# Graph attention masks: one AND for two source tiles, six mask buffers in three pairs, weighted features kept in the space of the head sums

**Profiler page.** How to read it: one execution, slowest core, us unless ns; L and a number is a source line. 1 busy time by engine, 2 the same in 40 slices (tenths; PEclk the granted TensorE clock), 3 DMA queues, 4 the chain that set the end, 5 groups by cost and what they waited for, 6 DMA issues and landing times.

```text
span 1147.9 us, 38720 instructions
## 1 busy us (share of the span) xinstructions
PE 836.7 (73%) x16892; PEld 761.1 (66%) x16892; DVE 1018.1 (89%) x1120; ACT 960.7 (84%) x510; POOL 88.3 (8%) x270
## 2 busy tenths in 40 slices
PE   3767766466677666776666665777389999999996
PEld 3667655266677666776666655767368787887784
DVE  5999997689999999999999999999977676779897
ACT  3777775399999999999999997999468687887885
POOL 0444442000000000000000004010000000000000
PEclk8888897678788897888989977988779999999998
DMA  8999992310100202002020020010000000000001
GB/s 264 405 403 417 406 413 87 106 76 3 75 3 3 77 3 75 3 3 77 2 76 3 3 76 3 8 39 3 2 1 1 1 1 1 1 1 1 1 5 33
DMA packets 21859, 90.59 MB, mean 79 GB/s; under 512 B 11232, under 2 KB 11488, under 8 KB 12512
## 3 DMA queue, kind: packets, MB, share of 16 engines
q1 hardware_dynamic: 20832, 88.35, 19.9%
q10 hardware_dynamic: 896, 0.20, 0.1%
HBM read 86.31 MB, written 2.23 MB: 77 GB/s over the span
## 4 chain that ended last, share of the span: by engine, by line
DVE 38%; PE 24%; issue 15%; ACT 12%; DMA 9%; DVEq 1%; ACTq 0%; POOL 0%; SPq 0%; POOLq 0%
PE bank L774 16%; DVE big L989 11%; DVE big L980 10%; DMA big<-in_adj_dram 8%; ACT big L581 6%; ACT low L581 4%; DVE big L859 4%; DVE ring L1084 3%; PE bank L737 2%; PE bank L788 2%; DVE low L959 1%; DVE low L980 1%; PE bank L785 1%; DVE low L968 1%; PE bank L719 1%
## 5 line engine op out<-in xcount | busy, mean ns | idle before, releaser
L581 ACT ACTIVATE big<-big,low 128x4096 fp8e4<-128x4096 f32 x108 | 394.7, 3696 | 12.3 <-PE bank L737 8.5
L737 PE MATMUL bank<-low,big 128*128 128x54 bf16 x6656 | 241.4, 197 | 151.3 <-DVE big L980 150.2
L737 PEld LDWEIGHTS bank<-low,big 128*128 128x128 fp8e4 x6656 | 222.3, 103 | 159.2 <-issue 159.0
L980 DVE TENSOR_TENSOR big<-big,adj 128x1024 int32<-128x1024 int32 x208 | 253.9, 1244 | 6.9 <-ACT big L581 4.4
L774 PE MATMUL bank<-ring,rhs 128*128 128x512 f32 x1024 | 249.6, 399 | 7.9 <-DVE ring L1084 6.9
L604 ACT ACTIVATE ring<-adj 128x2048 fp32r<-128x2048 fp8e4 x112 | 209.6, 1910 | 41.4 <-PE bank L774 41.3
L989 DVE TENSOR_SCALAR big<-big,low 128x4096 uint8<-128x4096 f32 x100 | 234.4, 2344 | 0.7 <-DVE low L1006 0.5
L774 PEld LDWEIGHTS bank<-ring,rhs 128*128 128x128 f32 x1024 | 190.9, 190 | 53.8 <-DVE ring L1084 13.5
L1084 DVE CAST ring<-adj 128x2048 fp32r<-128x2048 fp8e4 x144 | 173.9, 1223 | 40.3 <-PE bank L774 39.5
L581 ACT ACTIVATE low<-big,low 128x4096 fp8e4<-128x4096 f32 x48 | 177.3, 3694 | 0.0
L745 PE MATMUL bank<-low,adj 128*128 128x54 bf16 x4096 | 173.1, 198 | 0.0
(11 more groups left out here) (134 smaller groups left out, 482.7 us busy)
## 6 DMA issues: line engine op xcount, KB each, us to landing
big<-in_adj_dram SPq DMA_DIRECT2D x64, 1024.0 KB, 7.0
big<-scratch_rows SPq DMA_DIRECT2D x7, 2048.0 KB, 8.0
big<-scratch_rows SPq DMA_DIRECT2D x4, 512.0 KB, 4.1
feat<-in_x_dram SPq DMA_DIRECT2D x2, 512.0 KB, 5.6
scratch_x<-big SPq DMA_DIRECT2D x4, 256.0 KB, 3.3
big<-scratch_x SPq DMA_DIRECT2D x1, 1024.0 KB, 5.2
out_dram<-feat SPq DMA_DIRECT2D x8, 128.0 KB, 2.0
scratch_rows<-big SPq DMA_DIRECT2D x8, 16.0 KB
```

Source lines behind the costliest of these rows:

```text
L581: nc.scalar.activation(mask[k % RING].bitcast(FP8), s_row[e], ACT.Sigmoid, bias=k_cur[:, k:k + 1], scale=STEP, saturate=False).then_inc(cm ...
L737: last = nc.tensor.matmul(bank[SUM_BANKS[e][it // PER_BANK]][:, c0:c0 + C3], m8[:, it * P:(it + 1) * P], g[:, jt, e, :, :].rearrange("p q ...
L980: v.tensor_tensor(m32, m32, a32, ALU.bitwise_and).then_inc(mask_ready, 1)
```

**Old kernel.**

| | us |
|---|---|
| median of three runs | 1149.88 (1145.32 to 1150.02) |
| the profiled execution's own time | 1149.66 |
| its span in the profile | 1147.9 |
| DVE busy in the span | 1018.1 (89%) |
| ACT busy | 960.7 (84%) |
| PE matmul busy | 836.7 (73%) |

**Computes.**

```python
def _L1_gnn_ref(X, A, W, att_self, att_neigh, bias):
    feats = (X @ W).reshape(-1, H, D)                     # H = 8, D = 8
    a_self = jnp.einsum('nhd,hd->nh', feats, att_self)
    a_neigh = jnp.einsum('nhd,hd->nh', feats, att_neigh)
    scores = a_self.T[:, :, None] + a_neigh.T[:, None, :]
    scores = jax.nn.leaky_relu(scores, negative_slope=0.2)
    scores = scores + (-10000000000.0 * (1.0 - A))[None, :, :]
    attn = jax.nn.softmax(scores, axis=-1)
    out = jnp.einsum('hij,jhd->ihd', attn, feats) + bias[None, :, :]
    return jax.nn.relu(out.reshape(-1, H * D))

x = _layernorm(x + _L0_gnn_ref(x, adj, L0_gnn_W, L0_gnn_b), axis=-1)
x = _layernorm(x + _L1_gnn_ref(x, adj, L1_gnn_W, ...), axis=-1)
x = _layernorm(x + _L2_gnn_ref(x, adj, L2_gnn_weight), axis=-1)   # Chebyshev, K = 4
x = _layernorm(x + _L3_gnn_ref(0, x, adj), axis=-1)
```

**Change tried.** Two masks that lie next to each other in SBUF are ANDed by one DVE operation of 128x2048 int32, against two neighbouring adjacency tiles, at every second step. The ring has six buffers, in three such pairs; TensorE waits for a mask at every second step and still frees each buffer by itself. The room for the sixth buffer comes from g_val, the weighted features of the next pair of heads, which now lie in the space of the head sums r_h (between the last reading of the sums at step 8 and their next writing after step 32, ahead of which DVE waits for the last cast), and from the tile `moved` of the later layers. Several small tiles of the first and last layers are placed elsewhere.

```diff
--- before.py
+++ after.py
@@ -33,7 +33,7 @@
 STEP = float(2.0 ** 60)
 SLOPE = 0.2
 EPS = 1e-5
-RING = 5
+RING = 6
 DVE_SHARE = 25, 64
 
 
@@ -111,7 +111,7 @@
         epsc = sb("epsc", [P, 1])
 
 
-        sizes = [2 * T * C3, 2 * T * C, 2 * T * (D + 1), 4 * T * H, 2 * T * H, 4 * T, T * H, N // 4, 2 * T * C]
+        sizes = [2 * T * C3, 2 * T * C, 2 * T * (D + 1), 4 * T * H, 2 * T * H, 4 * T, T * H, 2 * N // 4, 2 * F]
         starts = [sum(sizes[:m]) for m in range(len(sizes))]
         with nc.sbuf_tensor("big", [P, 3 * N], F32) as big, nc.sbuf_tensor("low", [P, sum(sizes)], F32) as low:
             pass
@@ -124,8 +124,8 @@
         cols = low_part[5].rearrange("p (m k) -> p m k", m=2)
         n_cur, k_cur = cols[:, 0, :], cols[:, 1, :]
         den = low_part[6].rearrange("p (t h) -> p t h", t=T)
-        mask_4 = low_part[7]
-        g_val = low_part[8].rearrange("p (t e c) -> p t e c", t=T, e=2)
+        more_masks = low_part[7].rearrange("p (r n) -> p r n", r=2)
+        g_val = low_part[1].rearrange("p (t e c) -> p t e c", t=T, e=2)
 
 
         SLOTS = 5
@@ -133,7 +133,7 @@
         b_2 = sb("b_2", [P, T, F])
         rhs = sb("rhs", [P, T, 2, F], F32R)
         x2_tr = sb("x2_tr", [P, TP * P])
-        moved = sb("moved", [P, 2, 512])
+        moved = low_part[7][:, 0:1024].rearrange("p (a n) -> p a n", a=2)
 
         bank = [ctx.enter_context(nc.psum_tensor(f"bank{b}", [P, 512], F32)) for b in range(8)]
 
@@ -152,7 +152,8 @@
         x1_tr = big[:, 2 * N:2 * N + TP * P]
         s_rows = big[0:2 * H, 2 * N + TP * P:2 * N + 2 * TP * P].rearrange("p (b c) -> p b c", c=4 * P)
         s_row = [big[:, 0:N], big[:, N:2 * N]]
-        mask = [big[:, 2 * N + N // 4 * r:2 * N + N // 4 * (r + 1)] for r in range(4)] + [mask_4[:, :]]
+        masks = [big[:, 2 * N:2 * N + N // 2], big[:, 2 * N + N // 2:3 * N], low_part[7]]
+        mask = [two[:, N // 4 * r:N // 4 * (r + 1)] for two in masks for r in range(2)]
         g = aux[:, 0:T * C3].bitcast(BF16).rearrange("p (t e q c) -> p t e q c", t=T, e=2, q=3)
         g_next = aux[:, T * C3:2 * T * C3].bitcast(BF16).rearrange("p (t e q c) -> p t e q c", t=T, e=2, q=3)
         TF = T * F
@@ -163,11 +164,11 @@
         w1_d = early[:, 2 * F:2 * F + 2 * FN].rearrange("p (e n) -> p e n", e=2)
         ws_d = early[:, 2 * F + 2 * FN:2 * F + 2 * FN + 2 * H].rearrange("p (e h) -> p e h", e=2)
 
-        w2_d = low_part[8][:, 0:K * 2 * F].rearrange("p (k o) -> p k o", k=K)
-        fold = low_part[8][:, K * 2 * F:K * 2 * F + 2 * F].rearrange("p (m f) -> p m f", m=2)
+        w2_d = low_part[4][:, 0:K * 2 * F].rearrange("p (k o) -> p k o", k=K)
+        fold = low_part[8].rearrange("p (m f) -> p m f", m=2)
         scratch = big[:, T * F:2 * T * F].rearrange("p (t f) -> p t f", f=F)
-        prod = low[:, starts[8] - 12 * F:starts[8] - 8 * F].rearrange("p (a f) -> p a f", f=F)
-        square_4 = low[:, starts[8] - 8 * F:starts[8]].rearrange("p (a f) -> p a f", f=F)
+        prod = low_part[7][:, 1024:1024 + 4 * F].rearrange("p (a f) -> p a f", f=F)
+        square_4 = low_part[7][:, 1024 + 4 * F:1024 + 12 * F].rearrange("p (a f) -> p a f", f=F)
 
         x_loaded = [sem("x0_loaded"), sem("x1_loaded")]
         w_loaded = sem("w_loaded")
@@ -460,7 +461,8 @@
             pool.wait_ge(nmax_part, 1)
             nc.gpsimd.partition_all_reduce(nmax[:, 1, :], nmax[:, 0, :], P, RMAX).then_inc(nmax_ready, 1)
 
-            pool.wait_ge(g_loaded, PAIRS)
+            pool.wait_ge(cols_ready, PAIRS)
+            pool.wait_ge(cmp_act, sum(not on_dve(k) for k in range(STEPS)) * (PAIRS - 1) + 1)
             nc.gpsimd.memset(w2_d, 0.0).then_inc(w2_zeroed, 1)
 
             pool.wait_ge(den_inverted, 1)
@@ -486,7 +488,7 @@
             act.dma_start(b0_b[:, :], b0.rearrange("(a n) -> a n", a=1).to_broadcast([P, F])).then_inc(w_loaded, 16)
             act.dma_start(b1_b[:, :], bias1.rearrange("h d -> (h d)").rearrange("(a n) -> a n", a=1).to_broadcast([P, F])).then_inc(w_loaded, 16)
             for m, att in enumerate((att_self, att_neigh)):
-                act.dma_start(g_val[:, 0:4, :, :].rearrange("p t e c -> p (t e c)")[:, m * F:(m + 1) * F],
+                act.dma_start(low_part[2][:, m * F:(m + 1) * F],
                               att.rearrange("h d -> (h d)").rearrange("(a n) -> a n", a=1).to_broadcast([P, F])).then_inc(w_loaded, 16)
 
             act.sem_inc(w_issued, 1)
@@ -726,7 +728,8 @@
                 pe.wait_ge(g_loaded, pr + 1)
                 for k in range(STEPS):
                     e, jt, t = k // T, k % T, k // 2
-                    pe.wait_ge(mask_ready, STEPS * pr + k + 1)
+                    if k % 2 == 0:
+                        pe.wait_ge(mask_ready, STEPS // 2 * pr + k // 2 + 1)
                     pe.sem_inc(pe_passed, 1)
                     m8 = mask[k % RING].bitcast(FP8)
                     for it in range(T):
@@ -825,11 +828,11 @@
 
 
             dve.wait_ge(w_loaded, 16 * 8)
-            att_b = g_val[:, 0:4, :, :].rearrange("p t e c -> p (t e c)")
+            att_b = low_part[2]
             for m in range(2):
                 for e in range(2):
                     rows = slice(e * F, (e + 1) * F)
-                    tmp = g_val[rows, 4:6, :, :].rearrange("p t e c -> p (t e c)")[:, 0:F]
+                    tmp = low_part[2][rows, 2 * F:3 * F]
                     chain.do(v.tensor_tensor(tmp, w1_d[rows, e, 0:F], att_b[rows, m * F:(m + 1) * F], ALU.mult))
                     chain.do(v.tensor_reduce(w1_d[rows, e, F + m * H:F + (m + 1) * H],
                                              tmp.rearrange("p (h d) -> p h d", d=D), AX_X, ALU.add))
@@ -971,12 +974,10 @@
 
             def conj(pr, k):
 
-                if mine_of[k]:
-                    dve.wait_ge(cmp_dve, nd * pr + sum(mine_of[:k + 1]))
-                else:
-                    dve.wait_ge(cmp_act, na * pr + (k + 1 - sum(mine_of[:k + 1])))
-                m32 = mask[k % RING].bitcast(I32)
-                a32 = adj8[:, k % T, :].bitcast(I32)
+                dve.wait_ge(cmp_dve, nd * pr + sum(mine_of[:k + 2]))
+                dve.wait_ge(cmp_act, na * pr + (k + 2 - sum(mine_of[:k + 2])))
+                m32 = masks[k % RING // 2].bitcast(I32)
+                a32 = adj8[:, k % T:k % T + 2, :].rearrange("p a n -> p (a n)").bitcast(I32)
                 v.tensor_tensor(m32, m32, a32, ALU.bitwise_and).then_inc(mask_ready, 1)
 
             first = mine_of.index(True)
@@ -1015,8 +1016,8 @@
                 for k in range(k0, k1):
                     if k < STEPS and mine_of[k] and k not in done:
                         compare(pr, k)
-                    if k >= 1:
-                        conj(pr, k - 1)
+                    if k >= 2 and k % 2 == 0:
+                        conj(pr, k - 2)
                     if also is not None:
                         also(k)
                     if k in (T, STEPS):
@@ -1045,6 +1046,8 @@
                         fm = fac[:, m, :, bass.ds((pr + 1) * 2, 2)]
                         v.tensor_tensor(g_val[:, :, :, o:o + D], fh, fm.unsqueeze(3).to_broadcast([P, T, 2, D]), ALU.mult).then_inc(g_left, 1)
                         v.tensor_copy(g_val[:, :, :, o + D], fm).then_inc(g_left, 1)
+                if k == T:
+                    dve.wait_ge(g_made, pr + 1)
                 if k in (21, 27):
                     q = (k - 21) // 6
                     dve.wait_ge(g_cast, 2 * pr + q + 1)
```

**After the run.** The kernel now needs 0.87% more time.

| | before | after |
|---|---|---|
| median | 1149.60 us (6 runs) | 1159.36 us (6 runs, 1155.90 to 1160.68) |
| span of the profiled execution | 1147.9 us | 1157.7 us |
| ratio, 95% interval | | 1.0087 (1.0069 to 1.0105) |

What follows compares the result with a forecast made beforehand. The prediction took DVE and ACT, both nearly full in the attention stage, as the bound. 8 us of DVE saved, less 1 us at each of three pair changes and 1 us for the tail, gave about 4 to 5 us: 1145 us, range 1139 to 1155.

Steps and rivals of the forecast that it cites:

- The merged ANDs save 8 us of DVE: Attention stage, DVE: 0.06 to 0.07 us saved per merged pair, 128 of them: 8 us, 2 us per pair of heads.
- ACT's floor is 2.5 us under today's pace of 147 us: Attention stage: 39 masks and three casts take ACT near 144.5 of 147 us per pair of heads, a floor about 2.5 us lower.
- 1 us for each change of pair: At three changes of pair of heads, DVE's first compare directly follows the AND that PE must first use: 1 us lost each.
- 1 us for the tail: At the end of the attention stage, 1 us lost, counted against the saving.
- Coarser release makes ACT wait in every pair, near 1157 us: Rival: ACT waits for buffers in every pair of heads, 2 to 3 us above the saving; slower by over 0.5% got 0.17.

**Why the prediction was wrong.**

The forecast was 1145 us (range 1139 to 1155), faster by 4 to 5 us; the kernel took 1159.36 us, 0.87% slower (0.69 to 1.05%).

**The step that failed.** The forecast was a sum: 8 us of saved DVE work, less 4 us of new waits (1 us at each of three changes of pair of heads and 1 us in the tail). The saving was real but was worth nothing, as ACT sets the pace. The new waits were put at 4 us, and at nothing inside a pair; they are the term that was far too small, and the attention stage became 11.8 us longer. (A pair of heads is 64 steps with one mask each; the masks lie in a ring of buffers, five before, six with the change.)

**The main cause.** An AND over two masks gives TensorE both at once, the first up to a step later than before, and TensorE frees the buffers later. DVE, which runs its program in order, then stands at the places where it needs TensorE's sums or buffers (17.8 us in sum, 2.1 before), its next AND is late, and ACT, which sets the pace of the stage, stands for buffers 16.3 us, 8.5 before. With 1.6 us turned into 4.25 us at the very end, that is 7.8 + 2.7 = 10.5 us of the 11.8 us by which the stage grew. In seven of eight kernels, those before and after the change among them, the stage, less ACT's waits for buffers and DVE's last wait, is the same, 586.0 to 587.3 us. With all ANDs single again and nothing else changed, the kernel took 1144.9 us, 0.9961 of the one before: the merging alone costs 1.26%, and hid a gain.

**"The merged ANDs save 8 us of DVE": right, in size too.** From start to start a merged AND takes 2.20 us in place of 2.26, and DVE's busy time fell from 1018.1 to 1010.4 us. The Trainium skill, Advanced Engine Details and Errata, section The Read-Write Bubble, says that VectorE exposes the memory's latency between instructions; the trace agrees in kind, with 0.06 us of busy time left out per AND merged away (7.7 us over 128).

**"ACT's floor is 2.5 us under today's pace of 147 us": wrong, and it made the saving look usable.** 147 us was the width of the window that I read, not the length of a pair of heads. From one start of a pair to the next (DVE's short copy, at 375.39, 521.20 and 667.08 us before) it is 145.8 us. With single ANDs in six buffers ACT has no wait for TensorE in the middle pairs, and a pair takes 145.3 us. There were 0.5 us per middle pair to win, not 2.5, and the sixth buffer alone wins them; with the change the two middle pairs took 148.3 and 148.1 us. This is ACT in the kernel with single ANDs in six buffers, with only its own short gaps at the start of a pair and none ahead of the masks that follow:

```profile
517.68 0.26 ACT L579 ACTIVATE low<-low 128x64 f32 x1 [0.54 <-ACT big L589]
518.28 10.91 ACT L589 ACTIVATE big<-big,low 128x4096 fp8e4<-128x4096 f32 x3 [0.34 <-ACT low L579]
529.10 3.69 ACT L589 ACTIVATE low<-big,low 128x4096 fp8e4<-128x4096 f32 x1
```

DVE's saved time had no use: with the masks at the readings ANDed singly, the sums of the first head read one step later and the other 30 of 32 ANDs merged, it comes back as DVE waiting for ACT, 11.0 us against 5.1 us with single ANDs. Giving DVE more than 25 of the 64 comparisons, so that ACT has fewer, wasn't tried.

**"1 us for each change of pair": right in kind.** DVE's first compare there waited 1.05, 1.05 and 1.80 us, 0.2 before. **"1 us for the tail": too small, and most of the miss goes with the clock.** It was 2.7 us more. TensorE has two masks left after the last AND. It had stood 1.97 us and did them at a granted clock of 0.58, near the lower of its two levels (1.2 of 2.4 GHz), in 4.07 us; before, it had stood 1.86 us, and the last two masks took 2.71 us at a granted clock of 1.00. So about 1.4 of the 2.7 us go with the lower clock. With merged ANDs and the first head's sums read a step later the last two ran at 1.00, and the last wait was 2.85 us in place of 1.6: there the forecast of 1 us was near. DVE's last AND and its last wait, and TensorE's last two masks (length, then PE, PEld, DVE, ACT, POOL, granted clock, DMA share and rate), with the change:

```profile
824.00 2.28 DVE L981 TENSOR_TENSOR big<-big,adj 128x2048 int32<-128x2048 int32 x1
830.53 1.01 DVE L962 TENSOR_REDUCE low<-bank 128x162 f32<-128x486 f32 x2 [4.25 <-PE bank L748]
```

```profile
826.42:830.49 4.07, 4.07 (x96) 3.92 (x96) 0.00 (x0) 0.00 (x0) 0.00 (x0) 0.58 0.02 4
```

**Left out: the reading of the first head's sums, in the middle of each pair.** It is in step 33 and needs mask 31. With single ANDs the AND of mask 32 lay between, and DVE had no wait there; merged, it waited 0.57, 2.82, 2.36 and 3.67 us. The forecast looked for the places where DVE needs TensorE only at the changes of pair.

**Left out: the sixth buffer by itself.** With single ANDs, six buffers in place of five take the kernel from 0.9998 to 0.9961 of the time before (1150.1 and 1144.9 us).

**"Coarser release makes ACT wait in every pair, near 1157 us" was the rival, and its mechanism is what happened, in part.** Its price was 2 to 3 us per pair of heads, and the middle pairs grew by 2.5 and 2.3 us (from 145.8 us); ACT's waits for buffers in them are 2.9 and 2.8 us, 0.4 and 0.5 before. The late readings, which it did not have, are the other part. A slower kernel got a chance of 0.17 only, as the forecast spoke of mean loads per pair. But the load isn't even: DVE has its extra work in the first steps of a pair, ACT its casts from step 18 on. In the kernel with merged ANDs but for masks 30, 31, 62 and 63, and a reading one step later, ACT waits for buffers around step 14 and later in the pair DVE waits for ACT. So it seems that ACT must run ahead in the first part, and that the ring is what lets it; that is read off the traces and not shown by a run, as a ring of eight wasn't tried.

**How much is the readings, how much the rest.** With the masks ahead of the readings in the middle and at the end of a pair ANDed singly, and the first head's sums read a step later, the kernel took 1150.9 us, so 8 of the 14 us above single ANDs go with the readings. The other 6 stay with 30 of 32 ANDs merged; in the traces the stage is 4.0 us longer than with single ANDs, which is what ACT's waits for buffers grew by (9.7 against 5.5 us), and the other 2 us lie outside it, within the scatter of single executions. A later reading with all ANDs single wasn't run, so what it would give there is open.

**What to carry to other kernels.**

Merging two operations of a producer saves its fixed cost and delays its consumer by one item; where two engines share the production and a third frees the buffers, look first at which of the two has no slack. If it isn't the one that you relieve, the saving can be worth nothing, as here, and the delay is still paid. Give the ring its extra buffer first and by itself: here that was the only gain in the change. Take the period of a loop from two starts of the same instruction, never from the width of a window, and list every place where an in-order engine waits for the consumer, in mid loop too.

**What the runs showed of the hardware.**

**ANDs stretch while GpSimd works.** In the last pair of heads of every kernel GpSimd runs the division of six heads. Before the change:

```profile
697.44 4.81 POOL L361 TENSOR_TENSOR feat<-feat,low 128x1536 f32<-128x1536 f32 x1 [25.12 <-DVE low L1068]
702.43 4.24 POOL L362 TENSOR_TENSOR feat<-feat,b_b 128x1536 f32<-128x1536 f32 x1 [0.18 <-POOL feat L361]
```

```profile
697.26 2.25 DVE L989 TENSOR_SCALAR big<-big,low 128x4096 uint8<-128x4096 f32 x1
699.43 9.58 DVE L980 TENSOR_TENSOR big<-big,adj 128x1024 int32<-128x1024 int32 x3
```

Three ANDs took 9.58 us there, where three took 3.49 us at other times, while a compare that had begun 0.18 us ahead of GpSimd's first operation took 2.25 us, no longer than the mean of 2.34. ACT's longest wait for a buffer, 4.5 to 6.9 us in every kernel that was run, stands beside or right behind these ANDs. Before, and with the change:

```profile
705.20 3.71 ACT L581 ACTIVATE big<-big,low 128x4096 fp8e4<-128x4096 f32 x1 [4.50 <-PE bank L737]
712.77 3.71 ACT L583 ACTIVATE low<-big,low 128x4096 fp8e4<-128x4096 f32 x1 [4.63 <-PE bank L740]
```

With single ANDs in six buffers it is the only one that ACT has (5.5 us); no run moved GpSimd's work elsewhere, so what it costs in the end is open. The Trainium skill, SBUF — State Buffer, section Who interferes with whom, says that a VectorE instruction with two SBUF inputs contends with a GpSimd instruction that reads SBUF, and one with a single input does not unless it is in a two-port mode. The rows agree with the first half: an AND reads two tensors.

**PE paused inside a run of matmuls that wait for nothing.** In the changed kernel this stood in the middle of three of the four pairs of heads, after six of the 16 plain matmuls of step 30, with idle times of 0.54, 1.50 and 1.39 us put down to issue (first two lines, second pause), and it was 3.28 us once in the kernel whose masks ahead of the readings alone were ANDed singly (last line):

```profile
602.51 0.33 PE L748 MATMUL bank<-low,adj 128*128 128x54 bf16 x6
604.34 0.45 PE L748 MATMUL bank<-low,adj 128*128 128x54 bf16 x10 [1.50 <-issue]
```

```profile
604.55 0.45 PE L754 MATMUL bank<-low,adj 128*128 128x54 bf16 x10 [3.28 <-issue]
```

The pauses stand right ahead of the late readings and can make up to 3.4 of the 9.4 us of DVE's mid-pair waits. All four kernels that merge most of their ANDs have one at this place, of 0.2 to 3.3 us, and none of the other four. A 2 MB load of the next row of scores, or the load of x1 in the last pair, ran at those times, but no run tells whether the two belong together; with single ANDs one pause of 4.41 us (six buffers) or 4.20 us (five) stood elsewhere, and no wait of DVE for TensorE followed the first.

**TensorE's clock ahead of a late reading.** PE's granted clock in two stretches of the changed kernel, in the middle of the last pair of heads (columns: length, then PE, PEld, DVE, ACT, POOL, granted clock, DMA share and rate):

```profile
751.03:754.67 3.64, 3.64 (x96) 3.64 (x97) 3.64 (x3) 3.64 (x2) 0.00 (x0) 0.62 0.85 290
757.47:759.16 1.69, 1.69 (x58) 1.57 (x58) 0.00 (x0) 1.69 (x2) 0.69 (x2) 1.00 0.05 10
```

After it had stood 1.81 us, PE did masks 28 and 29 at a granted clock of 0.62 of full speed, near its lower level (1.2 of 2.4 GHz), with 1.62 us for the 32 mask matmuls of the second; later, at 1.00, a mask took 0.96 us. Over two whole middle pairs the granted clock was 0.84 and 0.91 before, 0.85 and 0.85 with the change, 0.87 and 0.89 with single ANDs in six buffers. TensorE stands for a third of the time in all of them. So the masks ahead of this reading ran slowly, but the means show no fall that goes with the merging alone; what part of the late buffers is the clock's wasn't isolated.
